# Weight conversion in 2 KB rows, another order of small work on VectorE, and wide projection rows in a layer kernel

**Profiler page.** One profiled execution on the slowest core, in us unless ns is written; L12 is line 12 of the kernel. 1 busy time (PEld: TensorE's weight loads), 2 busy tenths in 40 slices (PEclk: granted clock), 3 DMA queues, 4 the chain that ended last, 5 costly groups with the idle time before them and its releaser, 6 DMA issues.

```text
span 1397.9 us, 19421 instructions; the slowest of 8 cores (1367.6 to 1397.9 us)
## 1 busy us (share of the span) xinstructions
PE 1113.5 (80%) x6112; PEld 434.5 (31%) x6112; DVE 717.5 (51%) x947; ACT 495.5 (35%) x636; POOL 216.9 (16%) x409
## 2 busy tenths in 40 slices
PE   2811777256897999879899998797888999799998
PEld 0300322022232443323333333232233333243443
DVE  3511665024567656556666576576666651154321
ACT  3401543033344443225344443354444545221110
POOL 3500005000010222111111111110111111122221
PEclk8955996567587999999999999899899999989999
DMA  9999709952141444463344353432233335545554
GB/s 211 134 127 125 116 1 152 113 78 50 33 83 42 116 110 120 91 169 77 92 100 92 92 152 101 92 64 53 76 77 78 86 73 152 130 125 140 145 144 133
DMA packets 76720, 144.94 MB, mean 104 GB/s; under 512 B 35920, under 2 KB 38096, under 8 KB 75344
## 3 DMA queue, kind: packets, MB, share of 16 engines
q0 software_dynamic: 33360, 107.77, 38.1%
q1 hardware_dynamic: 43264, 35.94, 11.1%
HBM read 157.75 MB, written 29.49 MB: 134 GB/s over the span
## 4 chain that ended last, share of the span: by engine, by line
PE 54%; DMA 17%; DVE 12%; issue 7%; another core or an unknown queue 4%; ACT 3%; SPq 2%; DVEq 0%; ACTq 0%
PE ps L709 19%; PE ps L722 10%; PE ps L658 7%; DMA mrow<-mneg 6%; DVE mpart L903 5%; DMA rinv<-rscr 5%; PE ps L591 4%; PE ps L639 4%; DMA rscr<-dinv 3%; PE ps L687 3%; PE ps L542 2%; DMA dcol<-un 2%; PE ps L575 1%; DVE cen L986 1%
## 5 line engine op out<-in xcount | busy, mean ns | idle before, releaser
L903 DVE TENSOR_REDUCE mpart<-ps 128x2 f32<-128x1024 f32 (+2 forms) x320 | 340.7, 1065 | 219.3 <-PE ps L605 112.5
L822 ACT ACTIVATE Pt<-ps 128x1024 bf16<-128x1024 f32 (+1 forms) x320 | 286.4, 895 | 452.4 <-PE ps L605 225.7
L709 PE MATMUL ps<-xn,ring 128*128 128x512 bf16 x1536 | 371.7, 385 | 7.7 <-DVE actg L991 4.3
L516 POOL DMA_DIRECT2D ring<-wscr x320 | 171.7, 538 | 1138.1 <-PE ps L709 468.0
L709 PEld LDWEIGHTS ps<-xn,ring 128*128 128x128 bf16 x1536 | 148.6, 99 | 196.7 <-issue 38.6
L722 PE MATMUL ps<-h,ring 128*128 128x512 bf16 x768 | 184.9, 388 | 5.0 <-DVE h L996 5.0
L658 PE MATMUL ps<-Pt,VO 128*128 128x512 bf16 (+3 forms) x640 | 186.0, 375 | 0.0
L591 PE MATMUL ps<-K,Q 33*128 33x512 bf16 (+3 forms) x640 | 122.4, 375 | 78.2 <-DVE mpart L903 77.4
L639 PE MATMUL ps<-Q,K 33*128 33x512 bf16 (+3 forms) x640 | 121.4, 375 | 67.1 <-DMA Q<-mrow 57.6
L991 DVE SCALAR_TENSOR_TENSOR actg<-th,ps 128x512 f32<-128x512 f32 x96 | 66.0, 688 | 119.0 <-ACT th L854 118.4
L722 PEld LDWEIGHTS ps<-h,ring 128*128 128x128 bf16 x768 | 75.5, 100 | 97.5 <-issue 17.8
(11 more groups left out here) (70 smaller groups left out, 700.9 us busy)
## 6 DMA issues: line engine op xcount, KB each, us to landing
ring<-wscr POOLq DMA_DIRECT2D x320, 256.0 KB, 3.0
xf<-xT SPq DMA_DIRECT2D x8, 1024.0 KB, 35.4
resid<-xT SPq DMA_DIRECT2D x32, 256.0 KB, 7.8
rinv<-rscr SPq DMA_DIRECT2D x64, 128.0 KB, 5.2
out<-resid SPq DMA_DIRECT2D x32, 256.0 KB, 5.3
wscr<-wgT POOLq DMA_DIRECT2D x24, 256.0 KB, 62.0
wscr<-wuT POOLq DMA_DIRECT2D x24, 256.0 KB, 65.2
wscr<-wdT POOLq DMA_DIRECT2D x24, 256.0 KB, 47.0
```

What stands on the lines that cost most here:

```text
L516: e.dma_start(out=ring[t % RING], in_=wscr[src]).then_inc(ld_ring[t % RING], 16)
L709: mm = e.matmul(fb, ring[t % RING][:, k * 128:(k + 1) * 128], xn2[k], start=(k == 0), stop=(k == 7))
L822: e.activation(Pt[n % 2].rearrange("p (a t) -> p a t", a=2)[:, :, off:512], S_PS.rearrange("p (a t) -> p a t", a=2)[:, :, off:512], AF.Exp ...
L903: e.reduce_max(mpart[G % 2].rearrange("p (a x) -> p a x", a=2)[:, :, qt * 4 + rd:qt * 4 + rd + 1], frm.rearrange("p (a t) -> p a t", a=2)[ ...
```

**Timings so far.**

| | us |
|---|---|
| median of 3 runs | 1406.93 (1392.7 to 1407.14) |
| profiled execution, its own time | 1399.41 |
| its span, slowest core (core 1) | 1397.9 |
| spans of the eight cores | 1367.6 to 1397.9 |

**Task.**

```python
def attn(x, Wq1, Wk1, Wq2, Wk2, Wv, Wo, bo):       # 16 heads of 64, causal
    q1, k1 = heads(x @ Wq1.T, 4), heads(x @ Wk1.T, 4)
    q2, k2 = heads(x @ Wq2.T, 8), heads(x @ Wk2.T, 8)
    logits = (q1 @ k1.T) * (q2 @ k2.T) * 32 ** -0.5
    return merge(softmax(causal(logits)) @ heads(x @ Wv.T, 64)) @ Wo.T + bo
def ffn(x, w_gate, w_up, w_down):                  # int32 weights, hidden size 3072
    wg, wu, wd = w_gate / 127., w_up / 127., w_down / 127.
    return (silu(x @ wg.T) * (x @ wu.T)) @ wd.T
x = x + attn(layernorm(x))
x = x + ffn(layernorm(x))
```

**Patch.** Three things are changed. The projection weights are laid out on the host so that each partition's row is one contiguous piece (4 KB for the query and key weights, 16 KB for each half of the value weights), and the value weights get two buffers instead of one. The scratch tensor for the converted weights holds two tiles interleaved, so that the rows of 2 KB of one tile lie 4 KB apart. On VectorE, `done_in` takes a `late` argument: a gate or up bank whose last unit lies within 3 units of a slot's end is evacuated one slot later, the inversion of the sums comes at the third slot after its pair's end throughout, and the division comes ahead of the evacuations of its slot. The fill of the last chunk's section starts with two down tiles in a row instead of one and a pause, and the pause of the first chunk's section grows from 60 to 66 units.

```diff
-    d["wqkT"] = np.ascontiguousarray(Wqk.reshape(128, 8, 128).transpose(1, 2, 0)).astype(np.float32)
-    d["wvT"] = np.ascontiguousarray(np.asarray(Wv).reshape(1024, 8, 128).transpose(1, 2, 0)).astype(np.float32)
+    for name, w in (("wqkT", Wqk), ("wq2T", np.asarray(Wq2)), ("wk2T", np.asarray(Wk2))):
+        d[name] = np.ascontiguousarray(w.reshape(128, 8, 128).transpose(2, 1, 0).reshape(128, 1024)).astype(np.float32)
+    wvt = np.asarray(Wv).reshape(2, 512, 8, 128).transpose(0, 3, 2, 1)
+    d["wvT"] = np.ascontiguousarray(wvt.reshape(2, 128, 4096)).astype(np.float32)
...
-INVERT = {SLOT0[G // 8] + (G % 8 + 1) * NK[G // 8] + (3 if G < 7 else 2): G for G in range(8 * NCH - 1)}
-DIVIDE = {SLOT0[G // 8] + (G % 8 + 1) * NK[G // 8] + (6 if G < 7 else 5): G for G in range(8 * NCH - 1)}
+INVERT = {SLOT0[G // 8] + (G % 8 + 1) * NK[G // 8] + 3: G for G in range(8 * NCH - 1)}
+DIVIDE = {SLOT0[G // 8] + (G % 8 + 1) * NK[G // 8] + (6 if G < 7 or G % 8 == 7 else 7): G for G in range(8 * NCH - 1)}
...
-    if c > 0:
+    if c == NCH - 1:
+        s += [("down", c - 1, 4, 24, 24), ("down", c - 1, 5, 24, 24)]
+    elif c > 0:
         s += [("down", c - 1, 4, 24, 24), ("rest", c, 0, 0, 20)]
     else:
-        s += [("rest", c, 0, 0, 60)]
+        s += [("rest", c, 0, 0, 66)]
...
-def done_in(c, n):
+def done_in(c, n, late=0):
...
-    lo, hi = share(c, n), share(c, n + 1)
-    if n == 0:
-        lo = -1
     out, at = [], 0
     for (kind, cc, m, _, u) in SECTIONS[c]:
         at += u
-        if lo < at <= hi:
+        end = at + (late if kind in ("gate", "up") and m < 23 else 0)
+        if share(c, n) < end <= share(c, n + 1) or (n == 0 and end == 0) or (n == NS[c] - 1 and end > share(c, n + 1)):
             out.append((kind, cc, m))
...
-    wscr = nc.dram_tensor("wscr", [80, 128, 1024], BF16).ap()
+    wscr = nc.dram_tensor("wscr", [40, 128, 2, 1024], BF16).ap()
...
-                e.dma_start(out=wscr[t], in_=src).then_inc(wconv[t // 8], 16)
+                e.dma_start(out=wscr[t // 2][:, t % 2, :], in_=src).then_inc(wconv[t // 8], 16)
...
-                e.dma_start(out=ring[t % RING], in_=wscr[src]).then_inc(ld_ring[t % RING], 16)
+                e.dma_start(out=ring[t % RING], in_=wscr[src // 2][:, src % 2, :]).then_inc(ld_ring[t % RING], 16)
...
-                        for key in done_in(c, n - SLOT0[c]):
+                        if n in DIVIDE:
+                            divide(DIVIDE[n])
+                        for key in done_in(c, n - SLOT0[c], late=3):
                             section_vec(key)
                         for r in rounds[1:]:
                             reduce_round(*r, na, A_PS)
                             na += 1
-                        if n in DIVIDE:
-                            divide(DIVIDE[n])
```

More of the change, by code:

```diff
@@ L26, in host_weights @@
     Wqk = np.concatenate([np.asarray(Wq1), np.asarray(Wk1)], axis=0)
-    d["wqkT"] = np.ascontiguousarray(Wqk.reshape(128, 8, 128).transpose(1, 2, 0)).astype(np.float32)
-    d["wq2T"] = np.ascontiguousarray(np.asarray(Wq2).reshape(128, 8, 128).transpose(1, 2, 0)).astype(np.float32)
-    d["wk2T"] = np.ascontiguousarray(np.asarray(Wk2).reshape(128, 8, 128).transpose(1, 2, 0)).astype(np.float32)
-    d["wvT"] = np.ascontiguousarray(np.asarray(Wv).reshape(1024, 8, 128).transpose(1, 2, 0)).astype(np.float32)
+    for name, w in (("wqkT", Wqk), ("wq2T", np.asarray(Wq2)), ("wk2T", np.asarray(Wk2))):
+        d[name] = np.ascontiguousarray(w.reshape(128, 8, 128).transpose(2, 1, 0).reshape(128, 1024)).astype(np.float32)
+    wvt = np.asarray(Wv).reshape(2, 512, 8, 128).transpose(0, 3, 2, 1)
+    d["wvT"] = np.ascontiguousarray(wvt.reshape(2, 128, 4096)).astype(np.float32)
     woT = np.asarray(Wo).reshape(8, 128, 8, 128).transpose(0, 3, 2, 1)
@@ L86 @@
 HOST_SPECS = [
-    ("wqkT", [8, 128, 128], F32), ("wq2T", [8, 128, 128], F32), ("wk2T", [8, 128, 128], F32),
-    ("wvT", [8, 128, 1024], F32), ("woT", [8, 128, 1024], F32), ("bo_t", [128, 8], F32),
+    ("wqkT", [128, 1024], F32), ("wq2T", [128, 1024], F32), ("wk2T", [128, 1024], F32),
+    ("wvT", [2, 128, 4096], F32), ("woT", [8, 128, 1024], F32), ("bo_t", [128, 8], F32),
     ("wgT", [24, 128, 1024], I32), ("wuT", [24, 128, 1024], I32), ("wdT", [24, 128, 1024], I32),
@@ L143, in section @@
     if c > 0:
-        s += [("down", c - 1, 5, 24, 24)]
+        if c < NCH - 1:
+            s += [("down", c - 1, 5, 24, 24)]
         s += [("apply", c, kt, 0, 1) for kt in (0, 1, 2)]
@@ L251, in build @@
     xn = [sb("xn_0", [128, 4096], BF16, XN2), sb("xn_1", [128, 4096], BF16, HH)]
-    wv_sb = sb("wv_sb", [128, 8192], BF16, HH + 8192)
+    wv_sb = [sb(f"wv_{j}", [128, 4096], BF16, HH + 8192 + j * 8192) for j in range(2)]
     mean1 = [sb(f"mean1_{i}", [128, 512], F32, TH + i * 4096) for i in range(2)]
@@ L485, in _ @@
             for i, name in enumerate(("wqkT", "wq2T", "wk2T")):
-                e.dma_start(out=wqk_sb[i].rearrange("p (a j) -> p a j", a=8),
-                            in_=din[name].rearrange("a p j -> p a j")).then_inc(ld_wqk[i], 16)
+                e.dma_start(out=wqk_sb[i], in_=din[name]).then_inc(ld_wqk[i], 16)
             e.wait_ge(ld_x[1], 16)
             for j in range(2):
-                e.dma_start(out=wv_sb.rearrange("p (a j) -> p a j", a=8)[:, :, j * 512:(j + 1) * 512],
-                            in_=din["wvT"].rearrange("a p j -> p a j")[:, :, j * 512:(j + 1) * 512]
-                            ).then_inc(ld_wv[j], 16)
+                e.dma_start(out=wv_sb[j], in_=din["wvT"][j]).then_inc(ld_wv[j], 16)
             def convert(t):
@@ L575, in values @@
                     mm = e.matmul(bank(2 + u % 2), xn[c % 2][:, k * 512 + t * 128:k * 512 + (t + 1) * 128],
-                                  wv_sb[:, k * 1024 + half * 512:k * 1024 + (half + 1) * 512],
+                                  wv_sb[half][:, k * 512:(k + 1) * 512],
                                   start=(k == 0), stop=(k == 7))
```

**Predicted.** The prediction took the DMA engines, not arithmetic, to bound the kernel where the change acts. Its terms, 50 + 50 + 10 - 15 + 15 + 2 = 112 us, took 1,406.9 to 1,295 us, with 1,250 to 1,350 holding it 8 times in 10.

**Outcome.** Faster: a run takes 3.3% less time than it did.

| | before, us | after, us |
|---|---|---|
| undisturbed runs | 1392.7 to 1407.1 | 1348.8 and 1356.9 |
| median of all 4 runs | 1402.6 | 1388.4 |
| profiled execution | 1399.4 | 1356.9 |
| its span, slowest core | 1397.9 (core 1) | 1355.3 (core 4) |

The ratio of after to before is 0.9666 (95% interval 0.9608 to 0.9724), about 47 us less. Two of the four runs after had one die at a lower clock (0.79 to 0.83 against 0.90 to 0.91 on the other); they are in the median and not in the ratio. The forecast was 1,295 us, 112 us less.

The account below looks back on a forecast made before the run.

Parts of the forecast that it names:

- x waits behind long packets of the conversion: Preparation: it stands still 21.25 and 37.63 us for x behind 16 KB packets; some 50 of these 59 us come back.
- One reading: DMA queues, 70 to 130 us: taking turns packet by packet, each 2 KB packet of x waits behind a 16 KB one.
- the three transposes of row maxima: After the preparation: transposes costing 18.66, 22.86 and 26.50 us would take 6 us each, so 50 us come back.
- the first chunk's sharing of the DMA with conversions: First chunk: sharing the DMA with conversions lengthens its chains for sums and inverses, minus 15 us.
- 10 us for the clock: First slots: starting in a busy stretch instead of after a hole, where the granted clock is 5 to 8 tenths; 10 us.
- the terms of the forecast up to there: Up to slot 16: 50 us for x, 50 for the transposes, 10 for the clock, minus 15 for the shared DMA.
- VectorE's new order would bring 15 us: Slots: banks filling at a slot's end no longer precede the next maximum reduction, for which PE waits 74.7 us; 15 us.
- the wide projection rows would bring 2 us: Projection weight loads: wide rows shorten loads that share the same DMA engines; 2 us.
- short packets might slow the conversion: Strongest counter-case: 80 tiles end some 100 us later, PE waits for ring tiles, about 1,450 us; slower had chance 0.05.

**Why the prediction was wrong in size.**

The main cause of the 47 us is the rows of 2 KB. With this edit alone, the kernel took 0.9689 of the time before (0.9603 to 0.9775), against 0.9666 for everything. It has two halves. Loads of x no longer stand behind pieces of 16 KB, so the preparation ends 62 us earlier. And since the Pool queue issues its second batch of conversions only after the last chunk is normalised, that batch starts and ends earlier too: the DMA engines were idle from 170 to 210 us and full until 298, and are now full almost without a break until about 259. The direction and the cause were forecast; the size was more than twice too large. The step that failed is what the conversions would cost the first slots: 15 us were allowed, and it was some 56.

**That x waits behind long packets of the conversion, and that some 50 of 59 us would come back: right, and slightly low.** From 70 to 130 us the conversion's queue moved 5.87 MB in 3,227 packets instead of 6.11 MB in 746, and a load of 1 MB of x landed after 27.5 us instead of 73.9. Both waits on the chain went, and the first transpose of maxima began at 166 us instead of 228. One reading was off: of the 1,491 packets before, 405 were under 512 B, 373 of them the converter's, so that x moved some 713 pieces of 2 KB beside 373 of 16 KB. Two pieces of x went for each long one, and not one. The queues still took equal turns, 746 packets against 745. The Trainium skill ("DMA: Bandwidth & Descriptors", section "Queues, rings and completion order") says that each DMA engine takes the queues it has work for in turn and drains a whole packet before it switches. The trace agrees: only the length of the converter's pieces changed, and the other queue's part of the same 60 us rose from 1.46 to 2.10 MB. The other way round it shows as well: with all 80 conversions in one row and still in pieces of 16 KB, x cost 104 us on the chain and the kernel was no faster (1.0033).

**That the three transposes of row maxima would give back 50 us: near.** On the chain they took 18.66, 22.86 and 26.50 us before, and 10.26, 8.41 and 5.50 after, which gives back 44. I had allowed 6 us for each.

**That the first chunk's sharing of the DMA with conversions would cost only 15 us: this is the step that failed.** With the transposes and 10 us for the clock, the forecast had the stretch from the end of the preparation to slot 16 get 45 us shorter. It got 12 us longer on the slowest core: 99 us before (228 to 327), 112 after (166 to 278). With 44 us from the transposes and nothing from the clock, the sharing took some 56. The conversions had not become fewer, they had only moved to where the slots now are. Every pair of heads hands its maxima, sums and inverses through a train of small DMAs, and each car of it was slow beside a full DMA. A DMA of the sums landed after 15.0 us in the median from 185 to 260 us, against 2.6 over the run before; the one of the inverses after 15.4 against 2.8. Four pieces for sums and inverses stand on the chain between 200 and 267 us, 52 us together. In that time there is almost no slot: none started on the slowest core from 230 to 260 us, and at most four on any other. Pieces of 2 KB did not help these DMAs: beside pieces of 16 KB, the sums had landed after 14.0 us.

With the second batch of conversions left out, and the order of all instructions kept, the sums landed after 2.4 us and the inverses after 3.0, slots 8 to 16 took 24 us instead of 54, and the kernel took 1,310.6 us, 0.9243 of before. Slot 16 then led the kernel before by 104 us (measured on another chip), where the terms of the forecast up to there add up to 95. So the forecast had in effect counted the conversions' shadow as gone. I had not priced the chain for sums and inverses per link at all, only with 15 us for the chunk.

**That a busy stretch would lift the clock, for 10 us: wrong.** From 300 to 400 us the granted clock was 0.66 before and 0.66 after, and over the first 16 slots it was 0.70 before and 0.65 after. The hole did not go away: from 230 to 260 us PE stands idle again at a clock of 0.50, that is 1.2 GHz, now behind the first twelve slots.

**That VectorE's new order would bring 15 us: wrong.** The waits for the maxima did fall, from 77.4 to 49.8 us over the run, but the waits for the PSUM banks of the gate projection rose from 4.3 to 19.8 us, and those for the residual and the hidden activations rose too; all of PE's waits for VectorE and ScalarE in the slots add up to 110 us before and 115 after. Alone the order gave 1.0064 (1.0001 to 1.0127). It only changes which bank PE waits for.

**That the wide projection rows would bring 2 us: open.** All but the rows of 2 KB gave 0.9889, VectorE's order alone 1.0064; the difference would be some 1.7%, but the two were measured on different chips, and the wide rows were not run alone. The traces have something for it: the first transpose of maxima began at 164 to 172 us on the cores of two runs of the whole change, and at 170 to 184 us with only the rows of 2 KB, which ran on yet another chip; and from 240 to 270 us the DMA share was 0.75 with the wide rows and 1.03 without. In the whole change this gain cannot be seen beyond the intervals.

**That short packets might slow the conversion: it did not happen.** The queue's rate from 70 to 130 us was 5.87 MB against 6.11, and the stretches with full DMA engines add up to about the same time, some 168 and 86 us before and 259 after.

**What to carry to other kernels.**

When a background transfer saturates the DMA engines, cutting it into short pieces frees the large loads beside it, but its bytes stay; follow where in time they go, and price every dependent small DMA there at its loaded latency, link by link, not at its median over the run. A wait that goes away early is worth only the lead that is left at the next point where something else has to be finished. The start times of the slots show this: a lead of 79 us at slot 8 was 47 us at slot 16.

**What the runs showed of the hardware.**

A conversion of a 256 KB tile from one DRAM tensor to another with contiguous sides went as pieces of about 16 KB, as the packets of 8 KB and more show; a stride between the rows of the destination was enough to make them 2 KB, at nearly the same rate (6.11 and 5.87 MB in 60 us). Beside the long pieces, the queue of x had 745 packets to the converter's 746 in these 60 us. Beside such a stream, DMAs of 2 to 4 KB took about 15 us in place of under 3, and it made no difference to those of the sums whether the pieces were of 16 KB (14.0 us) or of 2 KB (15.0 us). A load of 1 MB, in contrast, fell from 73.9 to 27.5 us with the short pieces. The runs do not show why the small DMAs stay slow.
